# One plain pair of row tiles in place of two, x tiles issued by two queues

### What does this kernel compute?

```python
w = weights[subjects]                                  # 32 subjects picked out of 32 tables of 64x64
y = jnp.einsum('bct,bcd->bdt', x, w) + b.T             # x is (32, 64, 1024): 2048 rows of 1024
y = y.reshape(-1, 1024)
dots = softmax(y @ centroids.T / 0.1)                  # 64 clusters
hits = dots > 0.01
query_sel, cluster_sel = any(hits, axis=1), any(hits, axis=0)
row_sel = cluster_sel[assignments]
dense = y @ weight.T + bias                            # 2048x1024 by 1024x1024
out = x + where(query_sel[:, None] & row_sel[None, :], dense, 0)
```

### What was edited?

Pair 4 goes from the plain pairs to Strassen's, between pairs 2 and 5 (seven pairs by products, one plain). ScalarE's queue issues the second half of x tile 0 and x tiles 1 to 4, SyncE the others; SyncE reads the subjects of two tiles into registers in one step. The weights' blocks are loaded one or two tiles earlier. Around the removed products the order on ScalarE, VectorE, TensorE and GpSimd is new: T1's rounding stands between the upper parts of tiles 12 and 13, the differences of T2 and T4 come after the tiles 12 to 15, P2 of pair 7 and P5 of pair 6 move ahead of the count and of the spread. ScalarE's queue issues the last two stores.

```diff
-PLAIN = [3, 4]
-PAIR_ORDER = [6, 7, 0, 1, 2, 5]
+PLAIN = [3]
+PAIR_ORDER = [6, 7, 0, 1, 2, 4, 5]
-for _s, _t in ((0, 1), (1, 2), (2, 5)):
+for _s, _t in ((0, 1), (1, 2), (2, 4), (4, 5)):
...
 # sync
-            load_mix_w(0)
-            sp.dma_start(x_tile(0)[:, T // 2:T], x_rows[0:P, T // 2:T]).then_inc(x_loaded[0], 16)
-            for i in range(1, TILES):
+            subjects_at = subjects_of(0, 2)
+            load_mix_w(0, subjects_at[0])
+            load_mix_w(1, subjects_at[1])
+            for i in range(2, TILES):
+                if i % 2 == 0:
+                    subjects_at = subjects_of(i, 2)
...
-                load_x(i)
-                load_mix_w(i)
-                if i == 5:
-                    load_w("B11")
-                if i == 7:
+                if i >= X_BY_ACT:
+                    load_x(sp, i)
+                load_mix_w(i, subjects_at[i])
+                if i == 4:
+                    load_w(sp, "B11")
+                if i == 6:
                     sp.wait_ge(assign_ready, 1)
-                    load_w("B21")
+                    load_w(sp, "B21")
+                if i == 8:
+                    load_w(sp, "B12")
                 if i == 9:
-                    load_w("B12")
-                if i == 10:
                     sp.wait_ge(bias_spread, 4)
-                    load_w("B22")
+                    load_w(sp, "B22")
...
 # gpsimd
             lower(pool, 8, y_lo_even)
-
-            pool.wait_ge(y_lo_even, 6)
+            lower(pool, 10, y_lo_even)
             lower(pool, 12, y_lo_even)
...
             lower_left(("P5", 7))
+            lower_left(("P6", 6))
             make_s3(7)
             make_s2(7)
-            lower_left(("P6", 6))
...
 # scalar
+            act.dma_start(x_tile(0)[:, T // 2:T], x_rows[0:P, T // 2:T]).then_inc(x_loaded[0], 16)
+            load_x(act, 1)
             act.dma_start(cent_raw, ...).then_inc(cent_loaded, 16)
+            for i in range(2, X_BY_ACT):
+                load_x(act, i)
...
             upper(10)
             upper(11)
+            act.wait_ge(w_diff["T1"], 2)
+            round_w("T1", 0)
+            upper(12)
+            round_w("T1", 1)
+            upper(13)
             scores_from_psum(5)
             exponentials(5)
-            upper(12)
-            upper(13)
-            act.wait_ge(w_diff["T1"], 2)
-            round_w("T1", 0)
-            round_w("T1", 1)
             upper(14)
+            scores_from_psum(6)
             upper(15)
...
             round_w("T3", 1)
+            upper_left(("P1", 0))
+            upper_left(("P2", 0))
             act.wait_ge(w_diff["T4"], 2)
             round_w("T4", 0)
             round_w("T4", 1)
-            upper_left(("P1", 0))
-            upper_left(("P2", 0))
...
+            for h in range(2):
...
+                act.dma_start(out_rows[rows, ...], home("C12", 5)[:, part]).then_inc(stored_last, 16)
...
 # vector: the order from park("D22", 3) on
-  lower 10, 11; T2 = B22-T1 (two halves); park D11 4; bias 12; T4 half 0; centre 5; T4 half 1; hits 5; park D21 4;
-  bias 13; park D12 4, D22 4; ffn_bias; lower 13; bias 14, 15; lower 15; split T1 half 0; centre 6; hits 6;
-  split T1 half 1; centre 7; split T2 half 0; hits 7; query_bits; take_e1, sum_c11 6; hit_any; split T2 half 1
+  lower 11; bias 12, 13; ffn_bias; lower 13; T2 half 0; centre 5; bias 14, 15; hits 5; lower 15; split T1 half 0;
+  T2 half 1; split T1 half 1; centre 6; T4 half 0; hits 6; take_e1, sum_c11 6; split T2 half 0; centre 7; hits 7;
+  T4 half 1; split T2 half 1; hit_any; query_bits
...
 # tensor
             plain_product("D22", 3)
-            plain_product("D11", 4)
             mix_next(12)
+            mix_next(13)
             score(5)
-            plain_product("D21", 4)
-            turn_scores(5)
-            mix_next(13)
-            plain_product("D12", 4)
-            plain_product("D22", 4)
             mix_next(14)
             mix_next(15)
+            turn_scores(5)
             score(6)
             whole_product("P1", 6)
             turn_scores(6)
+            whole_product("P2", 6)
             score(7)
-            whole_product("P2", 6)
+            whole_product("P1", 7)
             turn_scores(7)
-            whole_product("P1", 7)
+            whole_product("P2", 7)
             pe.wait_ge(hits_ready, PAIRS)
...
-            whole_product("P2", 7)
+            whole_product("P5", 6)
             pe.wait_ge(any_ready, 1)
...
-            for p, s in PRODUCTS[4:-1]:
+            for p, s in PRODUCTS[5:-1]:
                 whole_product(p, s)
```

More of the change, by code:

```diff
@@ L72 @@
 FREED_AFTER = {"P1": "E1", "P2": "C11", "P6": "EV", "P5": "X", "P7": "C22", "P4": "C21", "P3": "C12"}
-PARKED_LATE = {0: [("D21", 3), ("D22", 3)], 1: [("D11", 4), ("D12", 4)], 2: [("D21", 4), ("D22", 4)]}
+PARKED_LATE = {0: [("D21", 3), ("D22", 3)]}
 PLAIN_FINISHED = [(b, s) for s in PLAIN for b in ("D11", "D12", "D21", "D22")]
+X_BY_ACT = 5
 BLOCKS = ("C11", "C22", "C21", "C12")
-PLAIN_BLOCKS = ("D11", "D21", "D12", "D22")
+PLAIN_PRODUCTS = [(b, PLAIN[0]) for b in ("D11", "D21", "D12", "D22")]
 TURN_OF = {}
@@ L81 @@
         TURN_OF[_b, _s] = sum(1 for b, s in TURN_OF if b == _b)
-PARKED_AT = {(b, s): 4 * m + n + 1 for m, s in enumerate(PLAIN) for n, b in enumerate(PLAIN_BLOCKS)}
+PARKED_AT = {product: n + 1 for n, product in enumerate(PLAIN_PRODUCTS)}
 TAKEN_AT = {step: n + 1 for n, step in enumerate(TAKEN)}
@@ L257, in adaln_ffn_kernel @@
         rest_ready, bias_diff = sem("rest_ready"), sem("bias_diff")
+        stored_last = sem("stored_last")
         late_masked, late_added = sem("late_masked"), sem("late_added")
@@ L264, in adaln_ffn_kernel, with load_x, load_w, subjects_of @@
         block = ctx.enter_context(nc.Block())
+        def load_x(eng, i):
+            eng.dma_start(x_tile(i), x_rows[i * P:(i + 1) * P, :]).then_inc(x_loaded[i], 16)
+        def load_w(eng, name):
+            rows, columns = int(name[1]) - 1, int(name[2]) - 1
+            source = ffn_w[rows * HC * P:(rows + 1) * HC * P, columns * BANK:(columns + 1) * BANK]
+            eng.dma_start(w_raw[name][:, :, :], source.rearrange("(c p) o -> p c o", p=P)).then_inc(w_loaded[name], 16)
         @block.sync
         def _(sp):
[L268 to L278, removed]
+            def subjects_of(first, tiles):
+                _, values = nc.values_load_multi_w_load_instructions(
+                    subj_i[0:1, first * PER:(first + tiles) * PER], engines=[mybir.EngineType.SP], min_val=0, max_val=S - 1,
                     skip_runtime_bounds_check_because="subjects are indices of the table")
+                return {first + n: values[n * PER:(n + 1) * PER] for n in range(tiles)}
+            def load_mix_w(i, of_tile):
                 for h, subject in enumerate(of_tile):
@@ L388, in _ @@
             store("C12", 7)
-            for s, t in ((0, 1), (1, 2), (2, 5)):
+            for s, t in ((0, 1), (1, 2), (2, 4), (4, 5)):
                 load_c22(s)
                 if t != 5:
-                    load_c11(2 if t == 1 else 5)
+                    load_c11(PAIR_ORDER[PAIR_ORDER.index(t) + 1])
                 store("C11", t)
@@ L395, in _ @@
                 load_c12(s)
[L396 to L399, removed]
+                if s == 0:
+                    store_parked("D21", 3)
                 store("C22", s)
                 store("C21", s)
-                store_parked(*second)
-                if t != 5:
-                    load_parked(*PARKED_LATE[t][1])
+                if s == 0:
+                    store_parked("D22", 3)
                 store("C12", s)
@@ L412, in _ @@
                 sp.dma_start(out_rows[rows, columns], home(b, 5)).then_inc(stored[b], 16)
[L413 to L418, removed]
             for b in BLOCKS[1:]:
-                sp.wait_ge(stored[b], 16 * len(PAIR_ORDER) + (16 if b == "C12" else 0))
-            for done in stored_c11:
-                sp.wait_ge(done, 16 * len(PAIR_ORDER) // 2)
+                sp.wait_ge(stored[b], 16 * len(PAIR_ORDER) - (16 if b == "C12" else 0))
+            sp.wait_ge(stored_last, 32)
+            for n, done in enumerate(stored_c11):
+                sp.wait_ge(done, 16 * ((len(PAIR_ORDER) + 1 - n) // 2))
             sp.wait_ge(parked_stored, 16 * len(PLAIN_FINISHED))
@@ L529, in _ @@
                     add_parked(*PARKED_LATE[s][0])
-                before = PAIR_ORDER[PAIR_ORDER.index(s) - 1]
-                if p == "P5" and before in PARKED_LATE:
-                    add_parked(*PARKED_LATE[before][1])
+                if (p, s) == ("P5", 1):
+                    add_parked(*PARKED_LATE[0][1])
                 n = PAIR_ORDER.index(s) + 1
@@ L549, in _ @@
             pool.wait_ge(rest_ready, 1)
-            pool.wait_ge(again_loaded["C12"][1], 16 * (len(PAIR_ORDER) // 2))
+            pool.wait_ge(again_loaded["C12"][TURN_OF["C12", 5] % 2], 16 * (TURN_OF["C12", 5] // 2 + 1))
```

(61 more changed lines are left out.)

### What does the profiler show before the change?

How to read it: one execution, slowest core, us unless ns; L and a number is a source line. 1 busy time by engine, 2 the same in 40 slices (tenths; PEclk the granted TensorE clock), 3 DMA queues, 4 the chain that set the end, 5 groups by cost and what they waited for, 6 DMA issues and landing times.

```text
span 230.1 us, 3200 instructions
## 1 busy us (share of the span) xinstructions
PE 217.0 (94%) x1164; PEld 186.2 (81%) x1164; DVE 168.9 (73%) x224; ACT 65.4 (28%) x100; POOL 125.4 (54%) x91
## 2 busy tenths in 40 slices
PE   8989789999999999979979999999999999999990
PEld 7889689898888988878758888788888888888880
DVE  7288999995459442288899599958997588568482
ACT  2434852830002000264328322222222222222100
POOL 1444444400000000038985999999997997997223
PEclk9999999999999999999999999999999999999998
DMA  4778999950000000010201201686457248136413
GB/s 143 236 207 274 332 386 365 384 195 0 0 0 0 3 0 0 1 48 0 91 3 46 91 0 46 223 266 245 138 172 283 91 151 261 48 101 239 165 46 137
DMA packets 17183, 31.16 MB, mean 135 GB/s; under 512 B 4176, under 2 KB 4432, under 8 KB 17168
## 3 DMA queue, kind: packets, MB, share of 16 engines
q1 hardware_dynamic: 16560, 29.90, 37.6%
q10 hardware_dynamic: 608, 1.07, 1.7%
HBM read 22.57 MB, written 8.39 MB: 135 GB/s over the span
## 4 chain that ended last, share of the span: by engine, by line
PE 58%; POOL 17%; SPq 9%; DMA 5%; issue 5%; ACT 3%; POOLq 1%; DVE 0%; DVEq 0%; ACTq 0%
PE bank L1074 31%; PE bank L1059 19%; POOL y_lo L454 5%; PE bank L990 5%; SPq L281 4%; DMA mix_w<-cond_w_dram 3%; PE ps_score_t L1009 3%; POOL s_keep L467 2%; POOL y_all L478 2%; POOL y_lo L428 2%; SPq L277 2%; POOL y_all L472 2%; SPq L269 2%; ACT t_hi L591 2%; POOL y_all L460 2%
## 5 line engine op out<-in xcount | busy, mean ns | idle before, releaser
L428 POOL TENSOR_TENSOR y_lo<-y_all,y_hi 128x1024 fp32r<-128x1024 f32 x7 | 16.7, 2386 | 74.9 <-ACT y_hi L567 74.9
L454 POOL TENSOR_TENSOR y_lo<-y_all,y_hi 128x512 fp32r<-128x512 f32 x32 | 45.6, 1429 | 9.9 <-ACT y_hi L653 9.5
L653 ACT ACTIVATE y_hi<-y_all 128x512 fp32r<-128x512 f32 x32 | 20.1, 632 | 63.3 <-PE bank L1074 58.9
L1074 PE MATMUL bank<-t_hi,y_hi 128*128 128x512 f32 x96 | 37.5, 390 | 0.0
L1074 PE MATMUL bank<-t_lo,y_hi 128*128 128x512 f32 x96 | 37.4, 389 | 0.0
L1074 PE MATMUL bank<-t_hi,y_lo 128*128 128x512 f32 x96 | 37.4, 389 | 0.0
L990 PE MATMUL bank<-mix_w,y_all 128*128 128x128 f32 x256 | 33.1, 286 | 3.2 <-DMA mix_w<-cond_w_dram 3.2
L990 PEld LDWEIGHTS bank<-mix_w,y_all 128*128 128x128 f32 x256 | 31.3, 199 | 4.8 <-DMA mix_w<-cond_w_dram 4.1
L567 ACT ACTIVATE y_hi<-y_all 128x1024 fp32r<-128x1024 f32 x16 | 16.7, 1057 | 44.3 <-PE bank L1059 23.7
L1074 PE MATMUL bank<-B_hi,y_hi 128*128 128x512 f32 (+1 forms) x72 | 27.9, 388 | 0.5 <-POOL y_lo L454 0.5
L1074 PE MATMUL bank<-B_hi,y_lo 128*128 128x512 f32 (+1 forms) x72 | 27.6, 384 | 0.0
(11 more groups left out here) (112 smaller groups left out, 395.9 us busy)
## 6 DMA issues: line engine op xcount, KB each, us to landing
y_all<-x_dram SPq DMA_DIRECT2D x15, 512.0 KB, 7.5
out_dram<-y_all SPq DMA_DIRECT2D x25, 256.0 KB, 2.9
y_all<-x_dram SPq DMA_DIRECT2D x20, 256.0 KB, 3.0
b_raw<-ffn_w_dram SPq DMA_DIRECT2D x4, 1024.0 KB, 8.3
more<-x_dram SPq DMA_DIRECT2D x7, 256.0 KB, 4.0
x_parked<-x_dram SPq DMA_DIRECT2D x4, 256.0 KB, 4.9
mix_w<-x_dram SPq DMA_DIRECT2D x3, 256.0 KB, 2.5
out_dram<-mix_w SPq DMA_DIRECT2D x3, 256.0 KB, 2.0
```

What stands on the lines that cost most here:

```text
L428: eng.tensor_tensor(y_lo[i // 2 % 2][:, k, :, :], y_all[:, i, :, :], y_hi[i // 2 % 2][:, k, :, :].bitcast(F32), ALU.subtract).then_inc(sig ...
L454: pool.tensor_tensor(lo, left_source(product), hi.bitcast(F32), ALU.subtract).then_inc(left_lo, 1)
L653: act.activation(left_parts(product)[0], left_source(product), ACT.Copy).then_inc(left_hi, 1)
L1074: mm = pe.matmul(bank[:, columns], a[:, c, :], b[:, c, columns], start=(c == 0 and m == 0), stop=(c == HC - 1 and m == 2))
```

### How fast was the old version?

| | |
|---|---|
| time, median of 3 runs | 232.88 us |
| profiled execution: time / span | 231.91 us / 230.1 us |
| busy: TensorE, VectorE, GpSimd, ScalarE | 217.0, 168.9, 125.4, 65.4 us |
| granted TensorE clock, mean | 0.997 |
| 10 to 20 us: TensorE busy, moved | 9.38 of 10 us, 219 GB/s |
| 20 to 30 us: TensorE, VectorE busy, moved | 8.28, 8.97 of 10 us, 344 GB/s |
| 60 to 70 us: TensorE, VectorE busy | 10.00, 4.24 of 10 us |
| 100 to 110 us: TensorE, VectorE busy | 8.34, 8.29 of 10 us |
| 110 to 120 us: TensorE, VectorE, GpSimd busy | 8.80, 9.79, 9.10 of 10 us |

### What did the forecast say?

The prediction took TensorE to bound the kernel nearly throughout where the change acts. Its sum was 232.9 - 2.7 (products) - 1.8 (start) - 0.5 (end) + 1.5 (wait for hits) = 229.4 us, range 226.0 to 232.8.

### What happened to the run time?

New time over old: 1.016, so slower.

The kernel after the change takes 236.3 us (median of 4 runs, 235.82 to 236.38), beside 232.5 us before: 1.6% slower (ratio 1.016, 95% interval 1.0115 to 1.0211). The interval reaches a little over 2%. In the later runs the kernel before took 232.27 us (18 runs, beside the first four experiments) and 232.18 us (13 runs, beside the last two). The ratios are of runs in the chip's faster state alone, which leaves out two of those 18 and one of four in the last experiment.

The account below looks back on a forecast made before the run.

Parts of the forecast that it names:

- the 2.7 us that Strassen's products save: On TensorE: a plain pair costs 21.9 us, by Strassen 19.1 us, so 2.7 us less on the path.
- the start: TensorE idles 3.2 us for mixing weights; ScalarE issuing first x tiles and two-tile register reads recover 1.8 us.
- a wait of 1.5 us at the count: TensorE's wait for the last hits, 1.2 us before, grows by 1.5 us.
- The end: The last stores no longer wait behind those that follow GpSimd's add at 225.33: 0.5 us won.
- VectorE's backlog: Before the clusters are counted: VectorE's list 27 us, about 29 with waits, against some 27 us of TensorE work.
- the later stretch: Where VectorE and GpSimd are full: claimed to stay as it was, apart from ScalarE's new order.
- The price of one VectorE instruction: In VectorE's list, T2's and T4's half differences were put at 1.22 us each, T1's and T2's splits at 1.83.

Follow-up runs that it names:

- the first four experiments: Kernel after with left side ahead of T2's rounding, 237.2 us; with old loading, 233.9; with both, 235.2; kernel before with new loading alone, 234.8.
- the last two: Kernel after with T2's and T4's differences early on VectorE, 231.6 us; the same with the old loading and P5's left side ahead of T2's rounding, 230.4.
- the last experiment: Kernel after with T2's and T4's differences early, the old loading and P5's left side ahead of T2's rounding: 230.4 us, ratio to before 0.9865.

### Why was the prediction wrong?

A gain of 3.5 us was forecast, and the kernel became 3.8 us slower (236.3 for 232.5 us in the same set of runs, 4.0 us beside the 232.3 us of the later ones). The main cause is VectorE's list. Pair 4's plain products had covered it; without them T2's and T4's four half differences (1.21 us each) fell among the last rounds of softmax, where VectorE was already full. With these four made earlier, during the one plain pair that is left, the kernel took 231.6 us in place of 236.3: 4.7 us. The second cause is the new loading, 2.4 us when undone in the kernel after (233.9 us) and 2.5 us when added alone to the kernel before (234.8 against 232.3 us). Together with the 2.7 us that Strassen's products save this makes 4.7 + 2.4 - 2.7 = 4.4 us, against 3.8 to 4.0 us measured. The parts were tried one by one, so their sum needn't close exactly.

Two steps of the forecast failed: the start, put at 1.8 us won, lost 2.4; and the stretch of products up to the first P3, which was said to stay as it was but for a wait of 1.5 us at the count, lost 4.7. Point by point:

- That a pair by products costs TensorE 2.7 us less than a plain one (19.1 for 21.9 us) held. The stretch of products that sets the end runs at 0.227 us a matmul before and after, 84 matmuls longer.
- The start was forecast as 1.8 us won; it lost 2.4. This step had the wrong sign and is the largest miss of the sum, 4.2 us. The chain before went through SyncE's issues, and the forecast took earlier issues for earlier work. But the first mixing matmul needs 32 KB of mixing weights. Both kernels issued them at about the same time (the second half at 4.8 us before and 4.6 after), and after the change ScalarE's queue had by then issued over 2 MB of x tiles: they landed at 10.7 in place of 7.0 us, and the first mixing matmul started at 10.79 in place of 7.24 us. The data came sooner on the whole (384 against 372 GB/s from 30 to 40 us, and the load was over some 7 us earlier, at about 42 us), but from 30 to 40 us VectorE is busy 9.97 of 10 us with either loading, so that the late start was not made up: the first plain product came at 42.07 and not at 40.27 us.
- The Trainium skill, page "DMA: Bandwidth & Descriptors", section "Issuing engines are not separate DMA queues", says that transfers started by different engines run on the same 16 DMA engines and interleave, and that a second issuer saves only the sequencer's time. The trace agrees: with x tiles issued by both queues the DMA share went from 0.54 to 0.75 in the first 10 us, and the landing of the mixing weights issued in the first 20 us rose from 2.4 to 5.4 us (medians).
- The end was forecast as 0.5 us won by storing the last block from another queue; it won nothing. From the start of VectorE's first step behind the last long run of matmuls to the end of the span it is 10.7 us before (219.42 to 230.1) and 10.6 us after (224.16 to 234.8). The last piece of the chain is GpSimd's add of another block in both.
- VectorE's backlog was named, and its wait was priced about rightly: TensorE's wait for the hits was to grow by 1.5 us and grew by 1.2, from 1.2 to 2.4 us. What failed is the sentence that the later stretch, where VectorE and GpSimd are full, stays as it was. The same late list holds GpSimd too, through ScalarE's queue, where T2's rounding stands before the left side of P5. GpSimd's list of sums and remainders, some 39 us from its first remainder to the first P3 in both kernels, began 6 us later against the first product, and it sets when TensorE gets the left sides. With the four differences early the wait for the hits fell by only 1.3 us (2.4 to 1.1), but the stretch from the first product to the first P3 by 4.7 (50.7 to 46.0).
- The price of one VectorE instruction was taken as fixed. A split took 1.21 us while GpSimd stood idle and 2.30 us beside GpSimd's sums. With the left side of P5 made ahead of T2's rounding, GpSimd began 5.7 us sooner against the first product, four of VectorE's pieces took 2.1 to 2.3 us each in place of 1.2, the last hits came 1.2 us later (102.35 for 101.14 us), and the kernel took 237.2 us. The Trainium skill, page "SBUF — State Buffer", section "SBUF: two separate sides", says that a GpSimd instruction that reads SBUF and a VectorE instruction with two inputs in SBUF take one pair of ports in turns, each for a whole instruction. The trace agrees: GpSimd's work, moved earlier, made VectorE's beside it later.
- TensorE's clock looks like a cause, and no run here shows it as one. It fell to half (1.2 GHz) after the standstill at 7 us, and again to 0.66 of full as a mean from 100 to 110 us, after the wait for the hits. But with the loading of before the stretch from the first product to the first P3 ran at a mean clock of 0.97 and not 0.93, and was only 0.8 us shorter (49.9 for 50.7 us). Of the four runs of the kernel after, two had a mean clock of 0.987 and took 236.25 and 236.35 us, and two had 0.970 and 0.975 and took 236.38 and 235.82 us. And with the new loading in the kernel before the clock stayed full at the start of the profile, and the first plain product was as late (42.28 us).

With the differences early, the loading of before and the left side first, the kernel took 230.4 us, 1.8 us below the one before. What stays open is the share of the left side's order in that. It cost about 1 us where VectorE was behind, and it was not tried apart from the loading once VectorE was relieved; the profiles hint that it still costs, as the stretch from the first product to the first P3 is 48.0 us with it and 46.0 without. The new loading was tried as one piece: the second queue, the registers of two tiles at once and the earlier blocks of weights were not told apart, nor was it tried how many x tiles ScalarE's queue may issue before the first mixing weights are held up.

### What carries over to other kernels?

Work that is taken off a full engine may have been the cover for another engine's list. Before it is removed, add up that other list over the stretch that is left, with the prices it has beside its neighbours, and follow every queue that hangs on it, not only the wait that the profile shows today. An idle stretch on an engine doesn't name its own cause: moving what ended it (here ScalarE's order) only moves the gap when the same late list feeds the next item too. And when a second queue starts bulk loads earlier, look at the small transfers on which the first instruction depends: here they landed 3.7 us later. To keep the bulk behind them would be the next thing to try; no run here did.

### What did the runs show of the hardware?

- An fp32 tensor_tensor of 128x1024 in SBUF took VectorE 1.21 us with GpSimd idle and 2.30 us beside GpSimd's tensor_tensors; GpSimd's own 128x512 pieces took 1.25 us, and up to 2.28 us in such stretches.
- The first two transfers of 16 KB landed in 2.6 and 2.2 us, and in 5.8 and 6.1 us where another queue had issued over 2 MB just ahead of them. In the first 20 us such transfers took 2.4 us (median) with a DMA share of 0.54 and 0.71, and 5.4 us with 0.75 and 1.00.
- TensorE stood still for 3.0 and 3.8 us near the start of two kernels with the same loading. After the one the clock was full, after the other it was at half (0.50) from 10 to 14 us and at 0.53 from 14 to 16.
